# Layer norm of a stage's first two batches placed in the last batches of the stage before it

## The diff under test

The norm's semaphores are allocated for each consuming stage ahead of all stages and are no longer cleared at a stage's end. In the last bodies of a stage, where no batch n + 2 is left, VectorE and GpSimd do the norm of batch n + 2 - 16 of the stage named as its `lead`; that stage's prologue then starts at batch `led` (2, but 1 in ctx1 and 0 in own0). moe0 leads for own1, net1 for ctx1 (one batch, its two norms over two bodies), own1 for net1, own0 for ctx0, ctx1 for net2, net2 for net3, net3 for ctx2, ctx2 for net4, net4 for ctx3. route0 and route3 are as before. In ctx0, ctx2 and own1 TensorE's wait for VectorE's zeroing of V (`v_ready`) moves from the start of the stage to before `shift(0)`. A function that nothing calls is dropped.

```diff
+def steps_ahead(dve, g, cfg, n, ahead, p):
+    if has(n, ahead):
+        return ln_steps(dve, cfg.ln, g, cfg, n + ahead, p)
+    if cfg.lead and n + ahead - B < 2:
+        return ln_steps(dve, cfg.lead.ln, g, cfg.lead, n + ahead - B, p)
+    return []
+
+def pool_ahead(pool, g, cfg, n, ahead, k):
+    if has(n, ahead):
+        ln_pool(pool, cfg.ln, g, k, n + ahead, twice=cfg.twice and k == 0)
+    elif cfg.lead and k < len(cfg.lead.norms) and n + ahead - B < 2:
+        ln_pool(pool, cfg.lead.ln, g, k, n + ahead - B, twice=cfg.lead.twice and k == 0)
...
 # in each attention, feed-forward and quantised stage, VectorE:
             def prologue():
-                front_vector(dve, s, g, cfg, 0, 0)
-                front_vector(dve, s, g, cfg, 1, 1)
+                for m in range(cfg.led, 2):
+                    front_vector(dve, g, cfg, m, m)
...
             def body(n, p):
-                steps = ln_steps(dve, s, g, cfg, n + 2, p) if has(n, 2) else []
+                steps = steps_ahead(dve, g, cfg, n, 2, p)
...
 # GpSimd:
-                if has(n, 2):
-                    ln_pool(pool, s, g, 0, n + 2)
+                pool_ahead(pool, g, cfg, n, 2, 0)
...
 # TensorE of ctx0, ctx2, own1:
-            pe.wait_ge(s.v_ready, 4)
-            pe.wait_ge(s.ones_ready, 1)
...
+                pe.wait_ge(s.v_ready, 4)
+                pe.wait_ge(s.ones_ready, 1)
                 shift(0)
...
 # feed_forward, VectorE and GpSimd:
+            def ahead(n, p):
+                if not (deep_lead and isinstance(n, int) and n >= B - 2):
+                    return steps_ahead(dve, g, cfg, n, 2, p)
+                first = ln_steps(dve, cfg.lead.ln, g, cfg.lead, 0, 0)
+                return first[0:3] if n == B - 2 else first[3:]
...
-                if has(n, 2):
-                    ln_pool(pool, s, g, 0, n + 2)
-                elif isinstance(n, int):
+                if not has(n, 2):
                     pool.wait_ge(s.target_ready, n - 1)
+                if deep_lead and not has(n, 2):
+                    ln_pool(pool, cfg.lead.ln, g, n - B + 2, 0, twice=cfg.lead.twice and n == B - 2)
+                else:
+                    pool_ahead(pool, g, cfg, n, 2, 0)
...
 # gated_experts:
+        @block.gpsimd
+        def _(pool):
+            for m in range(2):
+                front_pool(pool, g, cfg.lead, m)
...
+            lead = {B - 3 + m: ln_steps(dve, cfg.lead.ln, g, cfg.lead, m, m) for m in range(2)}
+            slots = [0, 2, 4, 6, 8]
...
             def body(n, p):
+                steps = lead[n] if isinstance(n, int) and n in lead else []
                 for u in range(U):
                     unit(n, u)
                     if u == LAG + 1 and has(n, -1):
                         final(n - 1, 1 - p)
+                    elif u in slots and slots.index(u) < len(steps):
+                        steps[slots.index(u)]()
```

More of the change, by code:

```diff
@@ L143, with norm_semaphores @@
 LN_SEMS = " ".join(f"{s}{k}" for k in range(3) for s in ("stats", "mean", "veps", "rstd", "norm", "gain", "shift"))
-def ln_sems(s, k):
-    return [(s.stats0, s.mean0, s.rstd0, s.norm0), (s.stats1, s.mean1, s.rstd1, s.norm1),
-            (s.stats2, s.mean2, s.rstd2, s.norm2)][k]
+def norm_semaphores(sem, name, norms):
+    out = []
+    for k, (gain, _shift, _keep) in enumerate(norms):
+        names = "stats mean veps rstd " + ("norm" if gain is None else "gain shift")
+        out.append(record(**{x: sem(f"{name}_{x}{k}") for x in names.split()}))
+    return out
 def ln_pool(pool, s, buf, k, n, twice=False):
-    _, mean, rstd, _ = ln_sems(s, k)
-    veps = (s.veps0, s.veps1, s.veps2)[k]
+    mean, rstd, veps = s[k].mean, s[k].rstd, s[k].veps
     wait_apart(pool, mean, NT * (n + 1))
@@ L182, in ln_steps @@
     for k, (src, dst, gain, shift) in enumerate(ln_chain(s, g, cfg, n, p)):
-        stats, mean, rstd, norm = ln_sems(s, k)
-        gs, ss = [(s.gain0, s.shift0), (s.gain1, s.shift1), (s.gain2, s.shift2)][k]
+        stats, mean, rstd = s[k].stats, s[k].mean, s[k].rstd
+        norm, gs, ss = (s[k].norm, None, None) if gain is None else (None, s[k].gain, s[k].shift)
         def gather(k=k, src=src, stats=stats, mean=mean):
@@ L216, in ln_steps, with front_vector @@
     return steps
-def front_vector(dve, s, g, cfg, n, p):
-    for step in ln_steps(dve, s, g, cfg, n, p):
+def front_vector(dve, g, cfg, n, p):
+    for step in ln_steps(dve, cfg.ln, g, cfg, n, p):
         step()
+def steps_ahead(dve, g, cfg, n, ahead, p):
[9 more added lines that the diff above has]
+        ln_pool(pool, cfg.lead.ln, g, k, n + ahead - B, twice=cfg.lead.twice and k == 0)
 def spread_over(steps, slots):
@@ L227, in spread_over, with front_pool, wait_normed @@
             for slot in slots}
-def front_pool(pool, s, g, cfg, n):
+def front_pool(pool, g, cfg, n):
     for k in range(len(cfg.norms)):
[L232 to L241, removed]
+        ln_pool(pool, cfg.ln, g, k, n, twice=cfg.twice and k == 0)
+def wait_normed(eng, cfg, n):
+    last = cfg.ln[-1]
+    eng.wait_ge(last.norm if cfg.norms[-1][0] is None else last.shift, NT * (n + 1))
 def narrow_self_attention(nc, g, name, cfg):
@@ L345, in body @@
                     maxima(n + 1, 0)
-                steps[0]()
+                for step in steps[:1]:
+                    step()
                 if nx:
@@ L349, in body @@
                     maxima(n + 1, 2)
-                steps[1]()
+                for step in steps[1:]:
+                    step()
                 if nx:
@@ L397, in body @@
                                            op=ALU.add).then_inc(s.bias_added, 1)
-                        if has(n, 2):
-                            ln_pool(pool, s, g, 0, n + 2)
+                        pool_ahead(pool, g, cfg, n, 2, 0)
             def prologue():
-                front_pool(pool, s, g, cfg, 0)
-                front_pool(pool, s, g, cfg, 1)
+                for m in range(cfg.led, 2):
+                    front_pool(pool, g, cfg, m)
             per_batch(pool, prologue, body)
@@ L720, in prologue @@
                     context(m, m)
-                    front_pool(pool, s, g, cfg, m)
-                front_pool(pool, s, g, cfg, 2)
+                for m in range(cfg.led, 3):
+                    front_pool(pool, g, cfg, m)
             def body(n, p):
@@ L1019, in body @@
             def body(n, p):
-                steps = ln_steps(dve, s, g, cfg, n + 2, p) if has(n, 2) else []
+                steps = steps_ahead(dve, g, cfg, n, 2, p)
                 nx, nxx = has(n, 1), has(n, 2)
                 def ln(k):
-                    if steps:
+                    if k < len(steps):
                         steps[k]()
@@ L1087, in body @@
                         mask(n, HG * gr + j)
-                    if gr == 0 and has(n, 2):
-                        ln_pool(pool, s, g, 0, n + 2, twice=True)
+                    if gr == 0:
+                        pool_ahead(pool, g, cfg, n, 2, 0)
                     for j in range(HG):
@@ L1097, in body @@
                                            op=ALU.add).then_inc(s.bias_added, 1)
-                    if gr == 1 and has(n, 2):
-                        ln_pool(pool, s, g, 1, n + 2)
+                    if gr == 1:
+                        pool_ahead(pool, g, cfg, n, 2, 1)
                     if gr == 2 and has(n, -1):
@@ L1103, in prologue @@
             def prologue():
-                for m in range(2):
-                    ln_pool(pool, s, g, 0, m, twice=True)
-                    ln_pool(pool, s, g, 1, m)
+                for m in range(cfg.led, 2):
+                    front_pool(pool, g, cfg, m)
             per_batch(pool, prologue, body, lambda: normalise(B - 1, 1))
@@ L1150, in prologue @@
                     project(m, m, "k")
+                act.wait_ge(s.v_ready, 3)
                 shift(0, 0)
@@ L1280, in prologue @@
                     maxima(0, i, 0)
+                pe.wait_ge(s.v_ready, 3)
                 shift(0)
@@ L1322, in _ @@
             per_batch(pe, prologue, body, epilogue)
[L1325 to L1333, removed]
@@ L1936, in prologue @@
                     context(m, m)
-                    front_pool(pool, s, g, cfg, m)
+                    if m >= cfg.led:
+                        front_pool(pool, g, cfg, m)
             def body(n, p):
@@ L1949, in body @@
                 normalise(n, 1)
-                if deep and has(n, 2):
-                    ln_pool(pool, s, g, 1, n + 2)
+                if deep:
+                    pool_ahead(pool, g, cfg, n, 2, 1)
                 normalise(n, 2)
@@ L2129, in feed_forward @@
     extra = len(cfg.residuals) - 1
+    deep_lead = cfg.lead and len(cfg.lead.norms) > 1
     with ExitStack() as ctx:
-        s = sem_space(nc, ctx, name, LN_SEMS + " xt_full xt_ready hidden_full hidden_ready out_full "
+        s = sem_space(nc, ctx, name, "xt_full xt_ready hidden_full hidden_ready out_full "
                       "residual_a residual_b target_ready")
@@ L2159, in prologue @@
```

(80 more changed lines are left out.)

465 lines of the change are left out of this document (16 added, 449 removed).

## The computation

```python
x = x + _L0_xattn_ref(_layernorm(x), ctx_512, ...)   # own + cross attention, 16 heads of 8
x = x + _L0_ffn_ref(_layernorm(x), ...)              # 16 experts, top 4, and a shared one
x = x + _L1_xattn_ref(_layernorm(x), ctx_512, ...)   # ln1, own attention, MLP, ln2, cross attention, MLP
x = x + _L1_ffn_ref(_layernorm(x), ...)              # ternary weights, relu
x = x + _L2_xattn_ref(_layernorm(x), ctx_512, ...)   # cross attention
x = x + _L2_ffn_ref(_layernorm(x), ...)              # ternary weights, quantised activations
x = x + _L3_xattn_ref(_layernorm(x), ctx_512, ...)   # cross attention, 16 heads of 64
x = x + _L3_ffn_ref(_layernorm(x), ...)              # 8 experts, top 2
```

## Where the time went without the edit

| | |
|---|---|
| time, median of three runs | 2626.4 us |
| profiled execution: its own time, its span | 2630.75 us, 2629.1 us |
| TensorE matmul busy | 1984.2 us (75%) |
| VectorE busy | 1703.0 us (65%) |
| ScalarE busy | 944.7 us (36%) |
| GpSimd busy | 997.9 us (38%) |
| TensorE granted clock, mean | 0.869 |

### One profiled run, no edit

One profiled execution on the slowest core, in us unless ns is written; L12 is line 12 of the kernel. 1 busy time (PEld: TensorE's weight loads), 2 busy tenths in 40 slices (PEclk: granted clock), 3 DMA queues, 4 the chain that ended last, 5 costly groups with the idle time before them and its releaser, 6 DMA issues. The chain is left out here.

```text
span 2629.1 us, 52642 instructions
## 1 busy us (share of the span) xinstructions
PE 1984.2 (75%) x17186; PEld 1291.4 (49%) x17188; DVE 1703.0 (65%) x4347; ACT 944.7 (36%) x1963; POOL 997.9 (38%) x1735
## 2 busy tenths in 40 slices
PE   3898867759998677777757898887777222599966
PEld 1555544446665344444446566676544111367742
DVE  2667647664444565566523799745677799578769
ACT  0343423332221344444434444441133344355521
POOL 3443421010000377777854344463210355344410
PEclk8999978859998798999979799998888555599969
DMA  4000000000000010001000000000000000000000
GB/s 128 2 0 0 1 1 1 0 1 0 0 0 29 2 27 18 18 18 26 20 18 1 12 1 0 1 0 32 1 1 0 1 0 0 1 1 0 1 5 28
DMA packets 23691, 25.95 MB, mean 10 GB/s; under 512 B 4704, under 2 KB 19488, under 8 KB 23456
## 3 DMA queue, kind: packets, MB, share of 16 engines
q1 hardware_dynamic: 23584, 24.58, 3.7%
HBM read 13.04 MB, written 2.10 MB: 6 GB/s over the span
## 5 line engine op out<-in xcount | busy, mean ns | idle before, releaser
L987 DVE TENSOR_REDUCE negmax<-bank 128x2 f32<-128x512 f32 x256 | 164.3, 685 | 98.8 <-PE bank L1214 98.8
L1923 POOL TENSOR_TENSOR E<-E,recips 128x512 f32<-128x512 f32 x128 | 134.0, 1047 | 238.9 <-DVE recips L1882 238.7
L1075 POOL TENSOR_TENSOR prob<-prob 128x256 f32<-128x256 f32 x256 | 180.1, 736 | 0.0
L1135 ACT ACTIVATE prob<-bank 128x512 f32<-128x512 f32 x256 | 132.2, 602 | 118.4 <-PE bank L1237 118.4
L385 POOL TENSOR_SCALAR_AFFINE_SELECT prob<-prob 128x256 f32<-128x256 f32 x256 | 99.9, 409 | 196.6 <-ACT prob L426 196.6
L306 DVE TENSOR_REDUCE negmax<-bank 128x2 f32<-128x512 f32 (+1 forms) x192 | 122.9, 683 | 68.0 <-PE bank L487 68.0
L2066 PE MATMUL bank<-KX,xT 128*128 128x512 f32 x256 | 144.8, 650 | 23.9 <-ACT KX L1977 19.1
L160 POOL TENSOR_SCALAR veps<-mv 128x2 f32<-128x2 f32 x160 | 35.6, 222 | 328.0 <-DVE mv L191 325.5
L426 ACT ACTIVATE prob<-bank 128x384 f32<-128x384 f32 x256 | 106.3, 496 | 124.3 <-PE bank L513 124.3
L1069 POOL TENSOR_SCALAR_AFFINE_SELECT prob<-prob 128x256 f32<-128x256 f32 x256 | 99.2, 414 | 129.6 <-ACT prob L1135 125.6
L162 POOL TENSOR_TENSOR rstd<-veps,minus_half 128x2 f32<-128x2 f32 x192 | 137.3, 715 | 16.0
(11 more groups left out here) (346 smaller groups left out, 5246.1 us busy)
## 6 DMA issues: line engine op xcount, KB each, us to landing
shared<-recips SPq DMA_DIRECT2D x64, 128.0 KB, 3.2
out_x<-X SPq DMA_DIRECT2D x16, 128.0 KB, 1.8
row_tile<-in_rows SPq DMA_DIRECT2D x1, 1792.0 KB, 13.9
weights_first<-in_L_w SPq DMA_DIRECT2D x3, 512.0 KB, 5.7
sums<-Oraw SPq DMA_DIRECT2D x64, 16.0 KB, 1.7
ctxT<-in_ctxT SPq DMA_DIRECT2D x2, 256.0 KB, 9.7
weights_first<-in_L_w SPq DMA_DIRECT2D x2, 256.0 KB, 4.6
weights_second<-in_L_w SPq DMA_DIRECT2D x2, 256.0 KB, 2.9
```

What stands on the lines that cost most here:

```text
L987: dve.tensor_reduce(negmax[:, qt, :].rearrange("p (g j) -> p g j", g=G)[:, g0:g0 + 2, 2 * jp + odd], two_groups(bank), AX_X, ALU.max, nega ...
L1075: pool.tensor_tensor(out=exps[:, 0:T], in0=exps[:, 0:T], in1=exps[:, T:2 * T], op=ALU.add).then_inc(s.summed, 1)
L1135: act.activation(prob[h % (2 * HG)][:, 0:512], SC[h % HG][:, :], ACT.Exp, scale=cfg.scale).then_inc(s.exp_done, 1)
L1923: pool.tensor_tensor(out=by_head(E[u]), in0=by_head(E[u]), in1=recips[u][:, :].unsqueeze(2).to_broadcast([P, HU, TC]), op=ALU.mult).then_i ...
```

## Measured

Run time went down by 1.2%.

The changed kernel takes 2597.73 us (median of four runs, 2589.66 to 2598.75) against 2626.35 us: ratio 0.9876, 95% interval 0.9861 to 0.9891. That is faster, by 28.6 us between the medians; the prediction said 2596 us.

A forecast was written before the change was run, and what follows sets the result against it. At each seam the VectorE and GpSimd norm chain, not any engine's throughput, was taken to set the time. About 36.5 us saved, 6 us coming back: likeliest 30 us less, 2596 us, range 2585 to 2607.

The forecast's parts named there:

- The sum at the seams: Nine seams between stages: about 36.5 us gained by taking the first batch's norm off the path, 6 us coming back.
- Own1, expected at 9 us: Start of own1: first transpose near 836.1 instead of 843.93 us, query copy no longer queued behind second norm; 9 us.
- Net4, expected at 5.4 us: Start of net4: two batches' norms, 2.7 us each, stand one after the other ahead of the first bias; 5.4 us.
- ctx0, at 4.3 us: Start of ctx0: TensorE's wait less some 1.4 us of last store and barrier; 8.6 us together with ctx2.
- Net3, at 2.9 us: Start of net3: first statistics to transpose, taken the same as net1's 2.9 us; 8.6 us for net1, net2 and net3.
- Ctx2, at 4.3 us: Start of ctx2: TensorE's wait less some 1.4 us of last store and barrier; 8.6 us together with ctx0.
- Ctx1, at 2.5 us: Start of ctx1: the norm follows the product of the weights; estimated gain 2.5 us.
- The term for ctx3: Start of ctx3: the norm follows the product of the weights; estimated gain 2.5 us.
- The terms for net1 and net2: Starts of net1 and net2: first statistics to transpose, 2.9 us in net1 and the same taken for net2.
- The work that came back: Last two or three upstream bodies: moved norms cost 6 us in all; moe0, ctx2, net4 and own1 named as exceptions.
- The rival: Upstream VectorE queue: 17 moved norms each cost 2.9 us, 49 us back, 2639 us; slower by over 0.2%: chance 0.02.

## Review

### Why the prediction was right

**The main cause.** The kernel got faster because TensorE no longer stands idle at the seams while VectorE and GpSimd normalise the first batch. With the norms alone put back into their own stages, and all else of the change kept, the kernel took 2624.91 us; unaltered, on the same chip, 2594.28 us, and the kernel before 2629.82 us. So where the norms stand is worth 30.6 us. The forecast was 2596 us and the measurement 2597.73 us, from 2626.35 us.

**The sum at the seams was right in the large, by terms too small and too large.** It counted 36.5 us to be gained and 6 us to come back. The gains below are read at the store of a stage's batch 7, in the middle of the stage. Own1, expected at 9 us: the first copy of its projected queries comes 9.5 us sooner after the last store of the stage ahead, and its store in mid-stage 10.4 us. Net4, expected at 5.4 us: 5.5 us. ctx0, at 4.3 us: 4.2 us. Net3, at 2.9 us: 2.7 us, but its own tail gave 2.5 us of it back. Ctx2, at 4.3 us: 7.0 us, beside a clock of 0.82 before and 0.84 after, at which TensorE was busy 2.9 us less for the same matmuls. Ctx1, at 2.5 us: TensorE had waited 2.0 us for the norm there, and the store comes 1.5 us sooner.

**The term for ctx3, 2.5 us, should have been nothing.** The step let the norm follow the product of the weights and hold up TensorE there. It does follow that product, but TensorE has the product of the context with these weights to do meanwhile: in the kernel before, its first transpose in ctx3 follows on those matmuls without a wait for the norm. The first pair of traces has ctx3 6.0 us shorter, which is no gain of the norm: in two traces with the same clock at its start, ctx3 took 235.1 us with the norms in their own stages and 235.1 us with them moved.

**The terms for net1 and net2 were mis-sized: 2.9 us forecast, 6.5 and 6.7 us measured.** The step took the norm's duration for the whole price of the seam. It missed the clock: near the end of a wait of 4.3 us TensorE's clock fell from 2.4 to 1.2 GHz, for 10.2 us, at the start of both stages. In the old kernel, with ten matmuls of a constant filling that wait and the norm left in place, the clock stayed at 2.4 GHz and the stages fell from 83.1 and 83.3 us to 79.4 and 79.5 us. So of each gain the clock is 3.7 to 3.8 us and the norm 2.8 to 2.9 us. The Trainium skill (TensorE: Matmul & The Clock Gate, "Why this matters for your kernels") advises against idle gaps of TensorE between bursts of matmuls because the clock drops; the traces agree, by a clock of 0.65 in the first 10 us of net1 before and 1.00 after.

**The work that came back was put in the wrong place in part.** moe0, named as a payer because it had no free slots, paid nothing: 251.5 us before and after, with two double norms in its last batches. VectorE has idle time of its own in each unit there, a unit being one of the nine pieces of a batch's work. Its timeline in moe0 of the changed kernel, one unit without a norm step (from 785.74) and one with (from 787.46), each row of L2040 being the start of a unit:

```profile
785.74 0.42 DVE L2040 TENSOR_TENSOR gated<-silu,bank 128x256 f32<-128x256 f32 x1
...
787.46 0.42 DVE L2040 TENSOR_TENSOR gated<-silu,bank 128x256 f32<-128x256 f32 x1 [0.77 <-ACT silu L2068]
...
788.33 0.61 DVE L207 SCALAR_TENSOR_TENSOR XA<-X,mv,row_tile 128x128 f32<-128x128 f32 x2
789.18 0.42 DVE L2040 TENSOR_TENSOR gated<-silu,bank 128x256 f32<-128x256 f32 x1 [0.25 <-ACT silu L2068]
```

The units start 1.72 us apart with the step of the norm or without it; the step only takes up the wait for ScalarE, which is 0.77 us behind the unit without one and 0.25 us behind the unit with one.

The tails that paid were own1 (10.4 us gained in mid-stage, 6.7 us at its end), net3 (2.7 and 0.2 us), net4 (5.5 and 4.0 us) and ctx1 (1.5 and 0.5 us), about 9 us against 6 us forecast; ctx2, which the forecast had named too, paid 0.2 us. Moe3, whose work is not moved, took 1.4 us longer, for a reason that stays open. That the norm itself is the cause of the tails was shown for own1 and net3: with the norms for net1 and ctx2 put back into those stages, net3 fell from 81.8 to 79.2 us, the 2.6 us that it had lost, and own1's end came 3.4 us sooner beyond its middle stores. For net4 and ctx1 it was shown together with all others: from the store of batch 7 to the last one net4 took 91.4 us before, 92.8 us after the change and 91.4 us with all norms put back, and ctx1 104.7, 105.7 and 104.8 us. In own1 GpSimd ends the stage; the timeline of the changed kernel in its last batches, GpSimd alone:

```profile
1305.63 1.87 POOL L1084 TENSOR_SCALAR_AFFINE_SELECT prob<-prob 128x256 f32<-128x256 f32 x4 [1.68 <-ACT prob L1149]
1307.47 0.22 POOL L163 TENSOR_SCALAR veps<-mv 128x2 f32<-128x2 f32 x1
1307.77 0.71 POOL L165 TENSOR_TENSOR rstd<-veps,minus_half 128x2 f32<-128x2 f32 x1
1308.45 2.78 POOL L1090 TENSOR_TENSOR prob<-prob 128x256 f32<-128x256 f32 x4
```

The norm's two instructions, about 1.0 us from 1307.47 to 1308.45, stand in a row of mask work that has no gap after its wait of 1.68 us for ScalarE. By these rows they account for up to 2 us of the tail for two batches, an estimate; the rest was not traced to a row. The rival, that each moved norm would hold up the queue for its full 2.9 us and the kernel would take 2639 us, fell with it: the 17 moved batches gave back some 9 us and not 49 us. Its price was low even by its own rule, since own1's two batches and ctx1's one carry two norms each, 20 norms in all.

**That the number came so close is in part luck.** Without ctx3 the mid-stage gains add up to 44.5 us instead of 36.5 us, mostly by the clock in net1 and net2, and some 10 us came back instead of 6 us. The two errors have opposite signs, so the net of the traces, some 34 us, stayed near the 30.5 us of the sum.

**The traces promise more than the times.** The first pair of spans differs by 41.2 us, the medians by 28.6 us; the two sets of timed runs (0.9861 to 0.9891, and 0.9852 to 0.9903 with the same kernel once more) have their ratio near 0.9876, which is 32.6 us of 2626.35 us. Part of the gap is shown: the traced execution of the kernel before had ctx3 at 238.5 us, while the same ctx3 code took 235.1 us in a kernel with the norms put back, and the changed kernel's two traces have ctx3 at 232.5 us where two kernels one edit away from it had 235.1 and 234.5 us. The changed kernel's traced executions, 2589.66 and 2590.06 us, were the fastest of their runs, the others taking up to 2601.67 us. Which stages were longer in those untraced runs stays open.

**A smaller part stays open.** TensorE's wait for the zeroing of V, put back to the start of its stages together with ScalarE's, made ctx2 4.0 us longer in one trace, but the kernel took 2597.96 us (2596.19 to 2607.41) beside 2594.28 us (2590.06 to 2601.67) without that edit. The ranges overlap, so what it is worth in the time is not resolved.

### What to carry to other kernels

At a barrier between stages, price the idle wait of TensorE twice: by its duration, and by the rows of granted clock behind it, since a wait of 4.3 us cost another 3.7 to 3.8 us here. Look first whether TensorE waits at all: in ctx3 the norm ran beside other work and moving it gained nothing. Work moved ahead of a barrier was free here where the engine that takes it has gaps near the end (moe0: 0.0 us) and was paid where that engine closes the stage (own1, net3: about 3 us each). Compare the store of a middle batch as well as the end of a stage, so that what the head gains and what the tail loses can be read apart.

### What the runs showed of the hardware that was not expected

With ten matmuls of a constant in the seam, recorded as 20 in 2.47 us, the clock stayed at 2.4 GHz all through net1 and net2; with none it was at 1.2 GHz for 10.2 us at the start of both.

One stage's length moves with the granted clock from execution to execution: ctx0 of one and the same kernel took 170.3 and 168.3 us at 0.80 and 0.81, and ctx2 of related kernels lay between 163.4 us at 0.84 and 176.0 us at 0.78 (the second with its norm in its own stage; before the change it took 170.2 us at 0.82). The Trainium skill (TensorE: Matmul & The Clock Gate, Part 1, "What's actually happening") says that the chip looks at TensorE's activity on a schedule that does not start with the kernel, so that the same kernel can differ from run to run; the two lengths of ctx0 agree that it differs, while no run here shows the schedule itself. A gain of 0.1 or 0.2% in such a kernel needs many runs: 19 of the kernel before lay between 2622.31 and 2633.75 us.
